# More products of the identity around the first turns, one-hots spread over the expert, two pieces of TensorE's work in another order

## What was changed

- In front of the first turn 20 products of the identity (first FFN) and 34 (second) in place of 14; between the first two turns 6 in place of 5; behind the second turn 12 in place of 5.
- The turn of the last block's logits is issued ahead of the shared FFN's first down, not behind it.
- In the experts stage the first expert's units 0 and 1 still write the code and two one-hot pieces each. From then on the code and two pieces for the expert after next are written in units 4, 5 and 6, and the two other pieces in units 0 and 1 of the next expert, one in each.
- In attention, in the first chunk of each block of four, the first half of the projection of the next block's values is issued behind one group of scores and one group of turned scores, not ahead of them.

```diff
--- before.py
+++ after.py
@@ -162,7 +162,8 @@
 
 
 COLS = CAP // P
-WARM_FIRST, WARM_BETWEEN, WARM_BLOCK = 14, 5, 3
+WARM_FIRST, WARM_BETWEEN, WARM_BLOCK = 14, 6, 3
+WARM_LAYER = (20, 34)
 AT_FIND = 9
 AT_TURN = 12
 AT_SPLIT = (2, 4, 6, 8)
@@ -563,11 +564,11 @@
             last.then_inc(tl_ready, 1)
 
         pe.wait_ge(con.ident_loaded, 16)
-        con.warm(pe, p.BANKS[7], WARM_FIRST)
+        con.warm(pe, p.BANKS[7], WARM_LAYER[r.layer])
         turn(0)
         con.warm(pe, p.BANKS[7], WARM_BETWEEN)
         turn(1)
-        con.warm(pe, p.BANKS[7], WARM_BETWEEN)
+        con.warm(pe, p.BANKS[7], 2 * WARM_BETWEEN)
         pe.wait_ge(gate_split, 4)
         for b in range(NB):
             if b == NB - 1:
@@ -581,8 +582,8 @@
             if b > 0:
                 logits_turn(b - 1)
         pe.wait_ge(ls_ready, NB)
+        logits_turn(NB - 1)
         p.shared_down(pe, 0)
-        logits_turn(NB - 1)
     return sync, scalar, vector, tensor
 
 
@@ -971,13 +972,21 @@
                 for u in range(UE):
                     if u == UE - 1 and not final:
                         x_low(e + 1, 1 - q, i + 1 + q)
-                    if u == 0 and not final:
-                        fd.code(dve, e + 1, e)
-                    if u < 2 and not final:
-                        fd.onehot(dve, e + 1, e, 2 * u)
-                        fd.onehot(dve, e + 1, e, 2 * u + 1)
+                    if first(e):
+                        if u == 0:
+                            fd.code(dve, 1, 0)
+                        if u < 2:
+                            fd.onehot(dve, 1, 0, 2 * u)
+                            fd.onehot(dve, 1, 0, 2 * u + 1)
+                    elif u < 2 and not final:
+                        fd.onehot(dve, e + 1, e, 2 + u)
                     if u == 4 and not final:
                         index(e + 1, 1 - q)
+                    if u >= 4 and u < UE - 1 and not last:
+                        if u == 4:
+                            fd.code(dve, e + 2, e + 1)
+                        else:
+                            fd.onehot(dve, e + 2, e + 1, u - 5)
                     n = e * UE + u
                     hid.product(dve, n + N0, u)
                     hid.high(dve, n + N0, u)
@@ -1922,10 +1931,13 @@
                         if j in (2, 3) and k in PART_PIECE:
                             project(b + 2, j - 2, PART_PIECE.index(k))
 
-                piece(0)
+                if j:
+                    piece(0)
                 if far:
                     scores(n + 2, b2, j2, b2 % 2, 2)
                 scores_turned(n, j, s, 3)
+                if not j:
+                    piece(0)
                 if far:
                     scores(n + 2, b2, j2, b2 % 2, 3)
                 products(n, b, j, s, 0)
```

## The computation

```python
# FFN (twice, x = x + 0.5 * ffn(layernorm(x)))
scores = softmax(x @ gate_w.T).T                  # 16 experts x 4096 tokens
topk_weight, topk_idx = top_k(scores, 512)        # each expert takes 512 tokens
xg = x[topk_idx]                                  # gather
h = gelu(einsum("ecd,eid->eci", xg, Wg)) * einsum("ecd,eid->eci", xg, Wu)
eo = einsum("eci,edi->ecd", h, Wd) * topk_weight[..., None]
out = zeros.at[topk_idx].add(eo) + (gelu(x @ Sg.T) * (x @ Su.T)) @ Sd.T
# attention: 16 heads of 16 features, 32 chunks of 128 tokens
intra = softmax(q @ k.T * scale) @ v              # in the chunk
inter = softmax(q @ k_means.T * scale, causal over chunks) @ v_means
x = x + (intra + inter) @ wo.T
```

## Where the time went without the edit

| what | before |
| --- | --- |
| time, median of 3 | 2024.38 us |
| the profiled execution: its time | 2019.49 us |
| the profiled execution: its span | 2017.5 us |
| TensorE matmul busy | 1898.4 us (94%) |
| TensorE weight load busy | 1659.3 us (82%) |
| VectorE busy | 1467.2 us (73%) |
| ScalarE busy | 777.7 us (39%) |
| GpSimd busy | 456.2 us (23%) |
| second FFN's start, 1225 to 1230 us: TensorE busy, granted clock | 4.24 of 5 us, 0.63 |
| the same, 1230 to 1235 us | 0.71 of 5 us, 1.00 |
| the same, 1235 to 1240 us | 4.84 of 5 us, 0.66 |
| first FFN's start, 5 to 10 us | 3.78 of 5 us, 1.00 |
| late in attention, 1200 to 1210 us | 9.07 of 10 us, 1.00 |

### One profiled run, no edit

The page is one execution under the profiler, slowest core; times in us unless marked ns, Lnnn a source line. Parts: engine busy times, 40 slices in busy tenths (PEclk is TensorE's granted clock), DMA queues, the critical chain, the costliest instruction groups (busy, mean ns, idle before and its releaser), DMA issues. The chain is left out here.

```text
span 2017.5 us, 35702 instructions
## 1 busy us (share of the span) xinstructions
PE 1898.4 (94%) x12391; PEld 1659.3 (82%) x12391; DVE 1467.2 (73%) x2966; ACT 777.7 (39%) x1358; POOL 456.2 (23%) x353
## 2 busy tenths in 40 slices
PE   7999999999999996799999996999999999999996
PEld 4888888888888884699998984788888888888885
DVE  6776778777787773777877656686777877778773
ACT  7334333333333332344444335433333333333331
POOL 0001223323333233111111100001133332332322
PEclk9999999999999998899999998999999999999998
DMA  8323444434444432845444405523344444443431
GB/s 277 79 43 71 122 122 105 131 108 118 118 109 121 114 88 71 186 127 140 134 128 117 117 29 188 152 32 74 101 120 126 105 128 110 118 118 107 121 108 21
DMA packets 154381, 227.07 MB, mean 113 GB/s; under 512 B 23972, under 2 KB 102308, under 8 KB 154020
## 3 DMA queue, kind: packets, MB, share of 16 engines
q1 hardware_dynamic: 120676, 182.43, 30.2%
q0 software_dynamic: 33024, 43.01, 12.4%
q10 hardware_dynamic: 576, 0.26, 0.1%
HBM read 170.07 MB, written 63.44 MB: 116 GB/s over the span
## 5 line engine op out<-in xcount | busy, mean ns | idle before, releaser
L125 PE MATMUL f_bank<-f_xth,f_w_part 128*128 128x512 f32 x2560 | 860.6, 397 | 0.0
L125 PEld LDWEIGHTS f_bank<-f_w_part,f_h_part 128*128 128x128 f32 x3840 | 500.4, 189 | 75.8 <-DVE f_h_part L384 38.9
L125 PEld LDWEIGHTS f_bank<-f_xth,f_w_part 128*128 128x128 f32 x2560 | 481.3, 188 | 98.3
L125 PE MATMUL f_bank<-f_w_part,f_h_part 128*128 128x256 f32 x3840 | 518.8, 285 | 32.2 <-DVE f_h_part L384 28.2
L125 PE MATMUL f_bank<-f_xtl,f_w_part 128*128 128x512 f32 x1280 | 503.5, 393 | 0.0
L361 ACT ACTIVATE f_x_or_hidden<-f_bank 128x512 f32<-128x512 f32 x320 | 192.2, 600 | 664.5 <-PE f_bank L125 664.4
L368 DVE TENSOR_TENSOR f_x_or_hidden<-f_x_or_hidden,f_bank 128x512 f32<-128x512 f32 x320 | 218.9, 684 | 253.9 <-ACT f_x_or_hidden L361 152.5
L125 PEld LDWEIGHTS f_bank<-f_xtl,f_w_part 128*128 128x128 f32 x1280 | 240.7, 188 | 37.5
L949 DVE TENSOR_TENSOR f_w_part<-f_w_raw,f_w_part 128x768 fp32r<-128x768 f32 x248 | 235.8, 952 | 18.2 <-ACT f_w_part L907 18.1
L384 DVE TENSOR_TENSOR f_h_part<-f_x_or_hidden,f_h_part 128x512 fp32r<-128x512 f32 x320 | 221.4, 692 | 29.8 <-ACT f_h_part L377 12.6
L907 ACT ACTIVATE f_w_part<-f_w_raw 128x768 fp32r<-128x768 f32 x248 | 209.1, 844 | 0.0
(11 more groups left out here) (209 smaller groups left out, 1847.2 us busy)
## 6 DMA issues: line engine op xcount, KB each, us to landing
f_w_raw<-in_expert_w SPq DMA_DIRECT2D x248, 384.0 KB, 3.1
at_k_stack<-k_rows SPq DMA_DIRECT2D x189, 64.0 KB, 2.4
at_q_stack<-q_rows SPq DMA_DIRECT2D x21, 512.0 KB, 7.5
q_rows<-at_q_part SPq DMA_DIRECT2D x32, 256.0 KB, 2.6
k_rows<-at_k_part SPq DMA_DIRECT2D x32, 256.0 KB, 8.5
table<-f_xn_or_y SPq DMA_DIRECT2D x8, 512.0 KB, 5.0
table<-f_gathered SPq DMA_DIRECT2D x8, 512.0 KB, 4.4
x_after_ffn<-f_xn_or_y POOLq DMA_DIRECT2D x8, 512.0 KB, 6.1
```

Of the source, the lines that this page charges most:

```text
L125: ins = pe.matmul(out, lhs[a], rhs[b], start=first and n == 0, stop=last and n == 2, skip_group_check=True)
```

## Timing with the edit

The kernel now needs 0.99% less time.

The changed kernel takes 2004.72 us (median of 4, 2002.64 to 2006.17) against 2024.1 us (median of 4, 2023.27 to 2026.79): a ratio of 0.9901, 95% interval 0.9884 to 0.9918, 19.4 us less. The profiled execution took 2004.91 us with a span of 2002.9 us; that of before had a span of 2017.5 us, so the two traces differ by 14.6 us, less than the medians, because the profiled execution of before (2019.49 us) was quicker than those timed beside it.

A forecast was written before the change was run, and what follows sets the result against it. The prediction took TensorE to bound the experts, held up once in each by VectorE. From 2024.4 us it took 23 us for the one-hots and 1.5 us for the last logits' turn: about 2000 us, range 1993 to 2010 us.

The forecast's parts named there:

- The one-hots: Experts: one piece fewer ahead of unit 1's product ends its down's 0.68 us wait; 21 to 28 us less, likeliest 23.
- The values' projection: Attention: moving it removes no work; it acts seven times, counted as 0 with 1 us allowed either way.
- The moved pieces: Experts' later units: VectorE idles 1.47 us before the product, one piece takes 1.17 us, so they should cost nothing.
- The slower kernel that was feared: Experts: pieces open waits in units 5 and 6, net 0.68 us more in each of 28, about 2043 us; slower 0.04.
- The products of the identity: FFN starts: further products lie in waits and a higher clock gives little; counted 0, at worst 1 us lost.
- The last logits' turn: Ahead of the first shared down: fills part of a 1.01 us wait, starts routing earlier; 1.5 us in all.

## Review

### Why the prediction was right in its total, and wrong about attention

The forecast was 2000 us, 1993 to 2010 us, faster; 2004.7 us were measured. The main cause of the 19.4 us is the spread of the one-hots: with it alone the kernel took 1995.1 us against 2023.9 us, 28.7 us less. The values' projection behind the scores took back about half: alone it made the kernel 15.4 us slower, and with it put back ahead of the scores the changed kernel took 1991.9 us.

- **The one-hots, forecast 23 us of 21 to 28 us: right in mechanism, a little small in size.** Two one-hots of 2.35 us in front of unit 1's product on VectorE made the down of unit 1 wait 0.6 to 0.76 us in each of 28 experts. One is left, and the wait is gone. The period fell from 36.41 and 36.49 us, in turn, to 35.49 us, 0.94 us for each expert on average and 26.4 us in 28: the wait itself, and about a quarter of a microsecond around it, of which the rows show that the down behind the wait took 1.69 us and the others 1.61 us. The forecast allowed 0.75 to 1.0 us and took 0.82 us. What was measured with this part alone, 28.7 us by the medians and 24.7 us by the ratio, with an interval of 20 to 30 us, agrees with the count. A one-hot takes 1.22 us for 1024 bf16 elements. The Trainium skill (VectorE: DVE Perf Modes, on the fixed extra latency per instruction) gives (N + 151) / 0.96 ns for an fp32 add of two tensors, which makes an estimate of 1224 ns at N = 1024. The mean of 1218 ns in the trace of the kernel before says that this bf16 comparison with broadcast operands takes as long.
- **The moved pieces cost nothing: right.** VectorE's idle time before the products of units 5 and 6 shrank from 1.47 us to 0.26 and 0.34 us, and no down waits there. The slower kernel that was feared, about 2043 us from new waits in those units, did not come.
- **The values' projection, counted as 0 with 1 us either way: the step that failed.** The argument was that the move takes away no work. But at the start of a block the scores wait for the maximum of their bank, which VectorE takes behind the keys' splits and sums, and the projection's 1.7 us filled that wait. Behind the scores it fills nothing, and TensorE waits 1.74 us in place of 0.88 us. That is 0.85 us a block. At three places the granted clock then fell to half for 3.4 us, and the block lost 2.1 to 2.4 us in place of 0.85 us. The forecast had the move act seven times; six block starts show the changed wait, and the first block's does not. These six cost 9.2 us: 5.1 us of waits and 4.1 us behind the falls of the clock. Attention as a whole took 462.6 us in place of 449.7 us. With the projection ahead of the scores again, but behind the turned scores, the kernel took 1994.2 us, by its ratio (0.9856 against 0.9853) as fast as with the old order. So it is the uncovered wait that costs, with the clock behind it, and not, or by 2 us at most, a later place as such. The 0.88 us of wait and VectorE's work during the projection stood in the trace of the kernel before; the forecast read no row of attention.
- **The products of the identity, forecast 0, at worst 1 us lost: missed by a little.** The waits did take them up: in the second layer the first turn started at the same time, and the first gate product still waited 0.62 us. But alone they gave 4.1 us (1.2 to 6.5 us). The forecast held that a higher clock gives little; the mean granted clock of the executions rose from 0.983 to 0.986, and executions of the kernel before that differ by as much differ by some 4 us. Which stretch gained is not shown by the traces.
- **The last logits' turn, forecast 1.5 us: about right, read from traces only.** From the turn of block 6's logits to the second shared down it was 11.54 us in the second layer and is 10.59 us, and 11.52 against 10.61 us in the first: 1.9 us together. The wait of 1.01 us in front of the first shared down is filled, and the next, while VectorE works at the softmax, is 1.47 us in place of 1.67 us.

The parts add up: -28.7 + 15.4 - 4.1 - 1.9 = -19.3 us, against -19.4 us measured. The last term is from traces, and each of the others has an uncertainty of 3 to 5 us; with the ratios in place of the medians the parts give -13.2 us against -20.0 us. So the agreement to 0.1 us is luck.

That the total lay in the range is in part luck too: the one-hots gave 2 to 6 us and the identity's products 4 us more than forecast, and this left room for a loss of 13 to 15 us that was not foreseen. Had the projection stayed in its old place, the 1992 us would have been just below the range.

### What to carry to other kernels

A piece of work on an engine that runs in order can also be a filler for the wait of what stands behind it. Before moving one, look at what the next instruction waits for and whether that is made while the piece runs; "no work is removed" says nothing of the time. Where periodic extra work on a side engine holds up the main one in one unit of eight, spread it over the units in which the timeline shows that engine idle for longer than a piece takes, and run a change of several parts with each alone: here one part of it hid a loss of 15 us behind a gain of 29 us.

### What the runs showed of the hardware

TensorE's granted clock fell to half behind a wait of 1.74 us in an otherwise busy stretch, for about 3.4 us each time, and at the same three of six block starts in two kernels, that with the whole change and that with the projection's move alone. At the other three the same 1.74 us had no such effect. A fall also came behind a shorter wait: in the kernel before the clock was at half from 1191.2 to 1194.6 us, where the longest wait of the ten microseconds ahead was 0.82 us and TensorE was busy for 9.05 us of them. Why the clock fell at these places and not at the others is open.

The twelve products of 256 columns of the projection took 1.63 us at the full clock and 2.70 us where the clock was at half for most of their time. The Trainium skill (TensorE: Matmul & The Clock Gate, on what is actually happening) says that throttled is the default state and activity releases the throttle, at 1.2 GHz against 2.4 GHz. The trace agrees with the two levels: the two durations are in a ratio of 1.66, and the clock was back before the longer one ended.

In sum attention kept TensorE busy 8.2 us longer for the same products and idle 4.8 us longer. Not all of the 8.2 us follows from the longer waits: the kernel with the projection behind the turned scores and ahead of the scores kept TensorE busy for 409.9 us in attention, 6.4 us more than the kernel before, with none of these waits.
